# The last block's hi/lo split moved wholly to VectorE, its statistics one group later, and one GpSimd key sum held until the split is done

## The edit

Before, ScalarE copies the two high parts of block 7's split, and after them VectorE subtracts; `stats(7)` stands after the two key groups of token tile 1 of block 6. After, VectorE makes the copies itself, as for block 6; `stats(7)` and the `rows(7)` that go with it stand one group (8 matmuls) later, as for block 6; and GpSimd's key sum of tile 1 of block 6 waits until block 7's split is done (`s_shl`). The semaphore between ScalarE's copies and VectorE is gone.

```diff
 # tensor_program
                     kvproj(i, s, 0, 2)
-                    if (i < 5 or i == 6) and s == 1:
+                    if i < 5 and s == 1:
                         stats(i + 1)
                     kvproj(i, s, 2, 3)
-                    if i == 5 and s == 1:
-                        stats(6)
+                    if i in (5, 6) and s == 1:
+                        stats(i + 1)
                     kvproj(i, s, 3, 4)
 # scalar_program
-            def split_hi7():
-                n = 7 - NPRE
-                A.wait_ge(s_mmst, 7)
-                A.wait_ge(s_xadd, 7 * n + 7)
-                A.activation(hl[:, 0, :], sumx[:, :], AF.Copy)
-                A.wait_ge(s_sadd, 7 * n + 7)
-                A.activation(hl[:, 2, :], sums[:, :], AF.Copy).then_inc(s_hi7, 1)
...
-                        if i == 6 and s == 1 and jt == 0:
-                            split_hi7()
...
-                        if i == 5 and s == 1 and jt == 2:
-                            rows(6)
-                        if i == 6 and s == 1 and jt == 1:
-                            rows(7)
+                        if i in (5, 6) and s == 1 and jt == 2:
+                            rows(i + 1)
 # vector_program, sums_of(i)
-                if i == 7:
-                    V.wait_ge(s_hi7, 1)
-                else:
-                    V.tensor_copy(hl[:, 0, :], sumx[:, :])
-                    dve_then(V.tensor_copy(hl[:, 2, :], sums[:, :]))
+                V.tensor_copy(hl[:, 0, :], sumx[:, :])
+                dve_then(V.tensor_copy(hl[:, 2, :], sums[:, :]))
                 V.tensor_tensor(hl[:, 1, :], sumx[:, :], hl[:, 0, :], ALU.subtract)
                 V.tensor_tensor(hl[:, 3, :], sums[:, :], hl[:, 2, :],
                                 ALU.subtract).then_inc(s_shl, 1)
 # gpsimd_program
                 for s in range(NSUB):
+                    if i == 6 and s == 1:
+                        G.wait_ge(s_shl, 8 - NPRE)
                     ksum(NSUB * i + s)
```

More of the change, by code:

```diff
@@ L233, in build_nc @@
         s_fold = S("s_fold")
-        s_hi7 = S("s_hi7")
         s_fold2 = S("s_fold2")
```

## What the kernel has to compute

```python
# x: 8 x 4096 x 1024, 16 heads of 64
y   = layernorm(x)
qkv = y @ w_qkv.T
q, k = relu(q), relu(k)
z   = 1 / (q . sum_n k + eps)
ctx = sum_n v k^T                       # per head, 64 x 64
x   = x + ((ctx q) * z) @ w_proj.T + b_proj
y   = layernorm(x)
x   = x + relu(y @ w1 + b1) @ w2 + b2
```

## Where the time went without the edit

| what | value |
|---|---|
| time, median of 3 runs | 1397.81 us (1397.45 to 1398.5) |
| the profiled execution's own time | 1398.41 us |
| its span, slowest core (core 6) | 1397.3 us |
| spans of cores 0 to 7 | 1396.1, 1394.6, 1393.3, 1393.6, 1392.6, 1397.2, 1397.3, 1396.7 us |
| granted TensorE clock, whole span, core 4 / core 6 | 1.000 / 0.994 |
| granted TensorE clock from 300 to 308 us, cores 0 to 7 | 0.68, 0.84, 0.90, 1.00, 1.00, 0.63, 0.62, 0.69 |
| busy on core 6: PE, DVE, ACT, POOL | 98%, 46%, 31%, 18% of the span |

### One profiled run, no edit

The page is one execution under the profiler, slowest core; times in us unless marked ns, Lnnn a source line. Parts: engine busy times, 40 slices in busy tenths (PEclk is TensorE's granted clock), DMA queues, the critical chain, the costliest instruction groups (busy, mean ns, idle before and its releaser), DMA issues.

```text
span 1397.3 us, 18738 instructions; the slowest of 8 cores (1392.6 to 1397.3 us)
## 1 busy us (share of the span) xinstructions
PE 1366.6 (98%) x6393; PEld 627.4 (45%) x6522; DVE 639.9 (46%) x942; ACT 429.0 (31%) x684; POOL 250.4 (18%) x188
## 2 busy tenths in 40 slices
PE   5999999989999999999999999999999999999999
PEld 1444444434444444444444444444444444444444
DVE  5357667671554443553335345433624443462122
ACT  3354445443541231232223113222321321232211
POOL 2032231222050121022003202200320220032000
PEclk8999999999999999999999999999999999999999
DMA  9956445601799004001200400130040004001001
GB/s 193 189 102 114 73 81 96 106 1 61 126 170 202 1 1 151 1 0 63 89 1 1 151 1 1 46 106 1 1 139 13 1 16 136 0 2 61 1 1 61
DMA packets 18299, 89.32 MB, mean 64 GB/s; under 512 B 2320, under 2 KB 2592, under 8 KB 13088
## 3 DMA queue, kind: packets, MB, share of 16 engines
q0 software_dynamic: 4704, 31.48, 14.5%
q1 hardware_dynamic: 13504, 56.63, 13.3%
HBM read 92.30 MB, written 25.17 MB: 84 GB/s over the span
## 4 chain that ended last, share of the span: by engine, by line
PE 94%; DVE 2%; issue 2%; DMA 1%; ACT 1%; SPq 0%; DVEq 0%; POOL 0%; ACTq 0%; POOLq 0%
PE PB L514 31%; PE PB L492 31%; PE PB L385 14%; PE PB L452 8%; PE PB L371 6%; PE PB L355 1%; PE PB L394 1%; DMA x1f<-xb 1%; DMA wq_sb<-wq 1%; PE PB L477 0%; DVE lnx L932 0%; PE PB L425 0%; SPq L1274 0%; DVE hl L887 0%; DVE sums L865 0%
## 5 line engine op out<-in xcount | busy, mean ns | idle before, releaser
L514 PE MATMUL PB<-h,w 128*128 128x512 bf16 x1999 | 445.5, 379 | 2.2
L492 PE MATMUL PB<-ln,w_sb 128*128 128x512 bf16 x1976 | 437.9, 379 | 2.4 <-ACT h L732 0.3
L732 ACT ACTIVATE h<-PB,b1c_sb 128x512 bf16<-128x512 f32 x256 | 175.7, 688 | 541.1 <-PE PB L492 534.7
L514 PEld LDWEIGHTS PB<-h,w 128*128 128x128 bf16 x2040 | 199.6, 98 | 240.7 <-issue 0.2
L492 PEld LDWEIGHTS PB<-ln,w_sb 128*128 128x128 bf16 x2016 | 197.2, 98 | 238.4 <-issue 0.7
L1077 DVE TENSOR_TENSOR x1b<-x1b,PB 128x512 f32<-128x512 f32 x95 | 65.3, 687 | 128.4 <-PE PB L514 127.9
L385 PE MATMUL PB<-wv_sb,lnx 128*128 128x512 bf16 x500 | 117.2, 384 | 0.6
L385 PE MATMUL PB<-wk_sb,lnx 128*128 128x512 bf16 x500 | 113.8, 379 | 0.7
L452 PE MATMUL PB<-qz,m_sb 128*128 128x512 bf16 x501 | 111.2, 379 | 0.6
L1165 POOL TENSOR_TENSOR kacc<-kacc,kt 128x1024 f32<-128x1024 f32 x31 | 68.8, 2219 | 205.8 <-ACT kt L675 205.6
L1077 DVE TENSOR_TENSOR x1a<-x1a,PB 128x512 f32<-128x512 f32 x96 | 66.0, 687 | 82.7 <-PE PB L514 81.9
(11 more groups left out here) (155 smaller groups left out, 938.7 us busy)
## 6 DMA issues: line engine op xcount, KB each, us to landing
w_sb<-w POOLq DMA_DIRECT2D x8, 1024.0 KB, 18.1
qz<-qsc SPq DMA_DIRECT2D x8, 1024.0 KB, 11.6
w<-w POOLq DMA_DIRECT2D x4, 2048.0 KB, 26.9
x1b<-xb SPq DMA_DIRECT2D x4, 2048.0 KB, 9.5
outb<-x1a SPq DMA_DIRECT2D x16, 512.0 KB, 3.5
outb<-x1b SPq DMA_DIRECT2D x15, 512.0 KB, 3.5
xa<-xb POOLq DMA_DIRECT2D x6, 1024.0 KB, 8.7
x1a<-xb SPq DMA_DIRECT2D x3, 2048.0 KB, 9.3
```

The costliest lines, as they stand in the source:

```text
L492: mm = T.matmul(PB[n % 2][:, :], w1_sb[:, w // 4, c, (w % 4) * 128:(w % 4 + 1) * 128], ln2[:, c, :], start=(c == 0), stop=(c == CK - 1))
L514: mm = T.matmul(PB[2 + m % 2][:, :], w2_sb[k][:, wl, d * 128:(d + 1) * 128], h[:, wl, :], start=(wl == 0), stop=(wl == QW - 1))
L732: A.activation(h[:, wl, :], PB[bank][:, :], AF.Relu, bias=b1c[:, QW * k + wl:QW * k + wl + 1]).then_inc(s_hev, 1)
```

## Measured

Run time stayed within half a per cent, down by 0.33%.

In runs side by side the kernel before took 1398.7 us (median) and the changed kernel 1394.39 us. The ratio is 0.9967 with a 95% interval of 0.9956 to 0.9977, so some 4.6 us (3.2 to 6.2) are saved. Executions that a lower clock on a whole die had disturbed are in the medians, but not in the ratio. The profiled execution after has a span of 1393.3 us on its slowest core (core 6, as before), against 1397.3 us.

What follows compares the result with a forecast made beforehand. TensorE was taken to bound the kernel, idle before block 7's statistics; 6.8 us at stake less 1.25 us of remaining wait and 0.4 us at block 7's keys gave 5.1 us saved, forecast 1392.9 us, range 1391.0 to 1395.4.

Steps and rivals of the forecast that it cites:

- The stake: Before block 7's statistics: TensorE's wait of 3.95 us plus 2.9 us of lowered clock after it, about 6.8 us.
- The first key sum in the way: In block 7's split: VectorE's first copy waits for the key sum ending at 296.75 us, leaving TensorE some 1.25 us wait.
- The clock after a short wait: Before block 7's statistics: a TensorE wait of some 1.25 us is too short to lower the clock.
- The step that failed: At block 7's keys: a second scaling collision (1.7 us) puts the last norm chunk at 318.7 us; TensorE waits 0.4 us.
- The strongest case for a slower kernel: Held and next two key sums stretch block 7's row factors, norm; TensorE waits 4 us, clock falls: 1398.5 us or more.

## Looking back

### Why the prediction was right

**The main cause.** TensorE waited 3.95 us before block 7's statistics, and on the slowest core ran at 1.2 GHz after the wait; the change cut the wait to 1.17 us, after which no core's clock fell. On the slowest core the stretch around the statistics, from one `context` product's start to the next, went from 15.48 to 9.78 us: 2.78 us of wait and 2.92 us of clock. On that core everything after it is equal within 0.2 us. The whole kernel gained 4.6 us (3.2 to 6.2); in the two traces the same core began the stretch 1.9 us later after the change, and such scatter of the start is why the stretch is the sharper measure.

**The stake.** The prediction put what could be had at about 6.8 us, 3.95 of wait and 2.9 of lowered clock. With full clock and no wait the stretch needs 9.78 - 1.17 = 8.61 us, so 15.48 - 8.61 = 6.87 us were there to be had. Counting the wait alone would have missed 2.9 of them.

**The first key sum in the way.** The prediction let VectorE's first copy wait until the unheld key sum of tile 0 was over, and so kept a wait of 1.25 us on TensorE. The copy took 2.10 us in place of 0.43 and ended just after that key sum; the wait was 1.17 or 1.18 us on every core. With the copies given back to ScalarE, and the rest of the change kept, they took 0.62 us each beside that key sum and the wait was 0.31 us. So of the three parts this one costs 0.86 us of TensorE's wait; in the time of the whole kernel the difference is not resolved.

The Trainium skill, on the page SBUF — State Buffer, section Who interferes with whom, says that VectorE and GpSimd share one pair of SBUF ports, and that a VectorE copy in a two-port mode and a VectorE instruction with two SBUF inputs contend there with a GpSimd instruction that reads SBUF. For the two-port modes it says that whoever issues first gets the pair for the whole instruction, while the other "fully blocks". This case agrees: copy, subtraction and scaling each lasted until 0.3 to 0.6 us after the end of the key sum beside them (2.10, 2.42 to 2.60 and 2.32 us against 0.41 to 0.69 alone), ScalarE's copies took their 0.62 us beside a key sum, and the shift whose second input lies in PSUM took 0.68 us at 308.67 us beside a key sum that began at 308.47.

**The hold and the later place.** The prediction took them together as what shortens the wait. With the hold taken out of the change the wait was 2.90 us, with the statistics put back one group 2.90 us too: each is worth 1.73 us of wait, the hold because a second key sum otherwise slips in between copies and subtractions (the first subtraction then took 2.42 us), the later place because one group of 8 matmuls fills that much. After either wait of 2.90 us the clock was lowered on seven of eight cores, and those kernels gained only 0.15 to 0.17%, half of what the change gains (0.33%). The hold added alone to the kernel before cut the wait to 2.03 us; two cores still lost their clock, and the gain was 0.19%. The later place alone was not run.

**The clock after a short wait.** That a wait of 1.25 us would be too short to lower the clock was a guess from no row. It held: full clock on eight of eight cores after 1.17 us. It had not held everywhere a little further up: after 2.03 us, with the hold alone, two of eight cores fell. So 1.25 us was on the safe side by luck as much as by judgement, and where between 1.17 and 2.03 us the first core would fall is not shown.

**The step that failed.** The prediction took off 0.4 us for a wait at block 7's keys, since a second scaling beside a key sum was to cost 1.7 us. (Its own terms, a last chunk at 318.7 us for a matmul at 318.5, give 0.2; and 5.1 us off 1397.81 give 1392.7 us, not the 1392.9 forecast. Both are small.) That wait didn't come: the keys' groups of block 7 ran through from 318.66 us, 16 matmuls in 3.62 us. The extra scaling cost 1.14 us (1.83 against 0.69), because the key sum had begun 1 us before it, and the row factors were done some 0.3 us sooner than reckoned: VectorE's variance step began 0.70 us after ScalarE's square, as in every kernel here with the copies on VectorE, and not 1.05 as in those with ScalarE's; why is open. The last chunk was ready at 319.69 us, about half a microsecond before its matmul (8 in a group of 1.73 us, so 318.66 + 7 × 0.216 = 320.17). Without the 0.4 us the forecast gain would have been 5.5 us, and the slowest core's stretch gave 5.70; that the whole kernel's 4.6 us lies nearer to 5.1 is chance, since its interval (3.2 to 6.2) holds both. The strongest case for a slower kernel, held key sums that delay the norm until TensorE waits 4 us there, did not come about either: the held sum ran from 300.94 to 303.07 us, beside the row factors, and the variance step took its usual 0.69 us at 302.80.

### What to carry to other kernels

Where TensorE waits in the middle of a dense pass, look at the granted clock and the duration of the matmuls right after the wait: here, on the slowest core, the clock cost 2.9 us beside a wait of 3.95, and cutting the wait to 1.17 us won back the 2.9 as well as 2.8 of the wait. Before moving work to VectorE, see what GpSimd does at that moment: in this kernel a VectorE copy from SBUF to SBUF, or an instruction with two SBUF inputs, lasted until the GpSimd pass beside it was over (2.10 us in place of 0.43 for a copy), while ScalarE's copy (0.62 us) and a VectorE instruction with a PSUM input (0.68 us) were not stretched. And take a change of several parts apart: two of these three parts take 1.73 us each off TensorE's wait, and the third puts 0.86 us back.

### What the hardware showed that was not expected

Cores that wait alike do not lose their clock alike, in the one profiled execution of each kernel. After a wait of 2.03 us two of eight cores fell to 1.2 GHz, after 2.90 us seven of eight in both kernels with that wait, after 3.95 us six of eight, after 1.17 and 0.31 us none. What it cost ran from 1.3 us (12.82 against 11.50) to 2.9 us (15.48 against 12.56). Nor does the fall always begin with the first matmul, even in one kernel: before the change the first statistics matmul after the wait already took 0.58 us on core 6, while on core 2 three took 0.38 us and the fourth 0.57; with the hold alone core 3 was slow from the first (0.57 us), and core 7 only after all four. Which cores fall in a given execution stays open; it wasn't tried.

GpSimd also pays: a key sum that began while VectorE's additions ran without a gap took 2.98 us in place of 2.13, in the kernel before and after alike.
